# Moving normalisation and layer 1's weights to ScalarE in a four-layer graph attention kernel

## The diff under test

- Layer normalisation goes from VectorE (subtract, multiply) to ScalarE (scale and bias). For this VectorE prepares the negated mean (`shift`) and GpSimd multiplies it by the inverse deviation in a second small step.
- Layer 1's weights max(v r, u) are formed as relu(v r - u) on ScalarE, and VectorE's mask step adds u back.
- Layer 0's denominators are formed as four columns; VectorE takes the reciprocal of 128x4 in place of 128x512, TensorE spreads it over the rows with four transposes (`rden`), and ScalarE copies it out.
- The rows of layers 0 and 1 land by DMA in the buffer in which they are used, and no longer pass through the shared ring of row buffers; that ring has 4 buffers in place of 3, for layers 2 to 4.
- The semaphores of elu are merged, and the order of all five lists is new.

```diff
-TM_RING, NM_RING, F1_RING = 4, 2, 3
+TM_RING, NM_RING, F1_RING = 4, 2, 4
...
     "tensor": """
...
-        ~skip.3 ~~wout.0 ~~wout.1 ~mlp2.0 ~mlp2.1 ~~xT.3 ~~h.3.0 ~~h.3.1 ~~h.3.2 ~~h.3.3 ~~rows.3 ~h.1.0
-        ~h.1.1 ~~score.3 ~h.1.2 ~h.1.3 ~rows.1 ~~heads.3.0.0 ~~heads.3.1.0 ~score.1 ~~heads_n.3.0.0
...
-        ~all_v.2 ~all_v.3 ~heads.2.2.0 ~heads.2.1.1 ~heads.2.2.1 ~heads.2.3.0 den""",
...
+        ~heads.2.2.1 den wide_out.0.0 rden ~heads.2.3.0 skip.0 ~heads.2.3.1 ~heads.2.4.0 ~heads.2.4.1
+        ~heads.2.5.0 ~heads.2.5.1 wide_out.0.1 ~heads.2.6.0 ~heads.2.6.1 ~heads.2.7.0 ~heads.2.7.1
+        wide_out.0.2 ~oT wide_out.0.3 ~wout.0 ~wout.1 mlp2.0 mlp2.1 ~xT.3 ~h.3.0 ~h.3.1 ~h.3.2 ~h.3.3 ~rows.3
+        h.1.0 h.1.1 ~score.3 h.1.2 h.1.3 rows.1 score.1 ~heads.3.0.0 res.0 ~heads_n.3.0.0 ~heads.3.1.0
...
                 def f1(r, l, h):
...
-                    sp.dma_start(f1_rows[f1_slot[job]][:, :], f1_dram[l][h].partition_broadcast(P)).then_inc(
-                        L[l].f1_loaded[h].sem, 16)
+                    out = L[l].stage.zb if l in WIDE else f1_rows[f1_slot[job]]
+                    sp.dma_start(out[:, :], f1_dram[l][h].partition_broadcast(P)).then_inc(L[l].f1_loaded[h].sem, 16)
...
                 def rstd(r, l):
...
                     gp.tensor_tensor(ly.rstd[:, :], ly.ve[:, :], minus_half[:, :], ALU.pow).then_inc(
                         ly.rstd_ready.sem, 1)
+                    gp.wait_ge(ly.rstd_ready.sem, ly.rstd_ready.upto(r, 1))
+                    gp.tensor_tensor(ly.shift[:, :], ly.shift[:, :], ly.rstd[:, :], ALU.mult).then_inc(
+                        ly.rstd_ready.sem, 1)
...
                 def mask(r, t):
-                    dve.tensor_tensor(Bs.pT[:, t, :], Bs.pT[:, t, :], maskT[:, t, :], ALU.mult).then_inc(masked.sem, 1)
+                    dve.scalar_tensor_tensor(out=Bs.pT[:, t, :], in0=Bs.pT[:, t, :], scalar=L[1].u[:, t, 0:1],
+                                             in1=maskT[:, t, :], op0=ALU.add, op1=ALU.mult).then_inc(masked.sem, 1)
...
                 def den(r):
-                    dve.reciprocal(A.rden[:, :], bank(("den",))[:, :]).then_inc(rden_ready.sem, 1)
+                    dve.reciprocal(A.rec[:, :], bank(("den",))[:, 0:NT]).then_inc(rec_ready.sem, 1)
...
-                def norm(r, l):
-                    for t in range(NT):
-                        dve.tensor_scalar(out[:, t, :], ly.stage.t[:, t, :], ly.mv[:, t, 0:1], ly.rstd[:, t:t + 1],
-                                          ALU.subtract, ALU.mult).then_inc(ly.norm_steps.sem, 1)
+                        dve.tensor_scalar(ly.shift[:, :], ly.mv[:, :, 0], -1.0, None, ALU.mult).then_inc(done.sem, 1)
...
+                def norm(r, l):
+                    act.wait_ge(ly.rstd_ready.sem, ly.rstd_ready.upto(r, 2))
+                    for t in range(NT):
+                        act.activation(out[:, t, :], ly.stage.t[:, t, :], ACT.Identity, scale=ly.rstd[:, t:t + 1],
+                                       bias=ly.shift[:, t:t + 1]).then_inc(ly.normed.sem, 1)
...
+                def wide_weights1(r, t):
...
+                    act.activation(Bs.pT[:, t, :], Bs.rb, ACT.Relu, scale=ly.v[:, t, 0:1],
+                                   bias=ly.nu[:, t, 0:1]).then_inc(ly.pT_steps.sem, 1)
...
                 def den(r):
-                    products(("den",), 1, lambda k: ones[:, :], lambda k: A.pT_sum, NODES,
-                             lambda k: pe.wait_ge(pT_summed.sem, pT_summed.upto(r, NT - 1)))
+                    for t in range(NT):
+                        last = pe.matmul(out[:, t:t + 1], A.pT_sum[:, t * P:(t + 1) * P], ones[:, 0:1],
+                                         start=True, stop=True)
+                    end(("den",), last)
+
+                def rden(r):
+                    for t in range(NT):
+                        last = pe.transpose(out[:, t * P:(t + 1) * P], A.rec[:, t:t + 1].broadcast_to([P, P]),
+                                            ident[:, :])
+                    end(("rden",), last)
```

More of the change, by code:

```diff
@@ L31 @@
 STAGE = {0: 0, 1: 1, 2: 1, 3: 2, 4: 2}
-TM_RING, NM_RING, F1_RING = 4, 2, 3
+TM_RING, NM_RING, F1_RING = 4, 2, 4
 SCHEDULE = {
     "sync": """
-        ~~f1.2.7 ~~fw.3 load_x ~load_res ~~~store_y ~~f1.3.0 ~~f1.3.1 ~~f1.3.2 ~~f1.3.3 ~fw.1 ~f1.1.0 ~~fw.4
-        ~~f1.4.0 ~~f1.4.1 ~~f1.4.2 ~fw.2 ~~f1.4.3 ~f1.2.0 fw.0 ~f1.2.1 ~f1.2.2 f1.0.0 ~f1.2.3 ~f1.2.4 ~f1.2.5
-        ~f1.2.6""",
+        load_x ~load_res ~~fw.4 ~~f1.4.0 ~~f1.4.1 ~fw.2 ~~f1.4.2 ~f1.2.0 ~f1.2.1 ~~f1.4.3 fw.0 ~f1.2.2 f1.0.0
+        ~f1.2.3 ~f1.2.4 ~f1.2.5 ~f1.2.6 ~f1.2.7 ~fw.3 ~f1.3.0 ~f1.3.1 fw.1 f1.1.0 ~f1.3.2 ~f1.3.3 ~~store_y""",
@@ L45 @@
[L45 to L49, removed]
@@ L50 @@
-        ~~heads.4.2.1 ~~heads_n.4.1.1 ~~heads_n.4.2.0 ~~heads.4.3.0 ~~heads_n.4.2.1 ~~heads.4.3.1 score.0
-        ~all_v.0 ~all_v.1 ~~heads_n.4.3.0 ~~~skip.4 ~~heads_n.4.3.1 ~heads.2.0.0 ~heads.2.0.1 ~heads.2.1.0
-        ~all_v.2 ~all_v.3 ~heads.2.2.0 ~heads.2.1.1 ~heads.2.2.1 ~heads.2.3.0 den""",
-    "vector": """
[L54 to L76, removed]
@@ L77 @@
-    "scalar": """
[L78 to L83, removed]
+        ~~heads.3.3.0 skip.1 ~~heads_n.3.2.0 ~~heads.3.2.1 ~~heads_n.3.2.1 ~~heads_n.3.3.0 ~~heads_n.3.3.1
@@ new lines @@
+        ~~heads.3.3.1 ~wide_out.1.2 ~res.1 xT.0 ~wide_out.1.3 mlp1.0 mlp1.1 mlp1.2 mlp1.3 ~~xT.4 ~~h.4.0
+        ~~h.4.1 ~~h.4.2 ~~h.4.3 ~xT.2 skip.2 ~~rows.4 ~h.2.0 ~h.2.1 ~~score.4 ~h.2.2 h.0.0 ~h.2.3 h.0.1
+        ~rows.2 h.0.2 ~score.2 h.0.3 ~~heads.4.0.0 ~~heads.4.0.1 ~~heads.4.1.0 ~~heads_n.4.0.0 ~~heads_n.4.0.1
+        ~~heads_n.4.1.0 ~~heads.4.1.1 rows.0 ~~heads.4.2.0 ~~heads_n.4.2.0 ~~heads.4.2.1 ~~heads_n.4.1.1
+        ~~heads_n.4.2.1 score.0 ~all_v.0 ~all_v.1 ~all_v.2 ~all_v.3 ~heads.2.0.0 ~~heads.4.3.0 ~heads.2.0.1
@@ new lines @@
+        wide_out.1.0 ~heads_n.3.0.1 wide_out.1.1 ~heads.3.0.1 ~heads.3.2.0 ~heads.3.1.1 ~heads_n.3.1.0
+        ~heads_n.3.1.1""",
+    "vector": """
+        ~~combine.3.1.0 ~~N.3.3 ~~combine.3.1.1 ~residual1.0.0 ~~combine.3.2.0 ~residual1.0.1 ~~combine.3.2.1
+        ~~combine.3.3.0 ~~combine.3.3.1 ~~quotient.3.0 ~~quotient.3.1 ~divide1.2 ~~residual3.3.0.0
+        ~~residual3.3.0.1 ~~residual3.3.1.0 ~~stats.3.0 ~divide1.3 ~~residual3.3.1.1 ~~stats.3.1 ~~stats.3.2
+        ~~stats.3.3 ~residual1.1.0 ~residual1.1.1 ~residual1.0.2 ~residual1.1.2 ~stats.1.0 ~stats.1.1
+        ~stats.1.2 ~stats.1.3 ~~rows.4.0 ~~rows.4.1 ~~score.4.0 ~~score.4.1 ~~score.4.2 ~~products.4.0
+        ~~products.4.1 ~~rest1.4.0 ~~rest1.4.1 ~~T.4.0 ~score.2.0 ~~T.4.1 ~rows.2.0 ~rows.2.1 ~~N.4.0
+        ~score.2.1 ~score.2.2 ~products.2.0 ~products.2.1 ~rest1.2.0 ~~N.4.1 ~~T.4.2 ~~N.4.2 ~rest1.2.1
+        ~~combine.4.0.0 ~~combine.4.0.1 rows.0.0 rows.0.1 ~~combine.4.1.0 ~~combine.4.1.1 ~~combine.4.2.0
+        score.0.0 ~T.2.0 score.0.1 ~~T.4.3 ~T.2.1 ~~N.4.3 ~~combine.4.2.1 wide_weights.0 wide_weights.1
+        wide_weights.2 ~T.2.2 ~combine.2.0.0 wide_weights.3 ~~combine.4.3.0 ~T.2.3 ~T.2.4 ~~combine.4.3.1
+        ~combine.2.0.1 ~combine.2.0.2 den ~~quotient.4.0 ~~quotient.4.1 ~combine.2.1.0 ~combine.2.1.1
+        ~combine.2.1.2 ~combine.2.2.0 ~combine.2.2.1 ~T.2.5 divide.0 ~combine.2.2.2 ~combine.2.3.0 ~T.2.6
+        ~combine.2.3.1 ~combine.2.3.2 ~combine.2.4.0 ~~residual3.4.0.0 ~combine.2.4.1 ~combine.2.4.2
+        ~combine.2.5.0 ~combine.2.5.1 ~combine.2.5.2 ~T.2.7 divide.1 ~combine.2.6.0 ~combine.2.6.1 fold.0.0
+        ~combine.2.6.2 ~combine.2.7.0 ~combine.2.7.1 ~combine.2.7.2 ~quotient.2.0 ~quotient.2.1 fold.0.1
+        divide.2 ~~residual3.4.1.0 ~~residual3.4.0.1 fold.1.0 fold.2.0 fold.1.1 ~~residual3.4.1.1 divide.3
+        fold.2.1 ~residual2.0 ~stats.2.0 fold.3.0 ~residual2.1 fold.3.1 ~stats.2.1 ~stats.2.2 ~stats.2.3
+        ~~stats.4.0 ~~stats.4.1 ~score.3.0 ~~stats.4.2 ~rows.3.0 ~rows.3.1 ~score.3.1 ~score.3.2 ~products.3.0
+        ~products.3.1 ~rest1.3.0 ~rest1.3.1 rows.1.0 rows.1.1 ~T.3.0 score.1.0 score.1.1 ~N.3.0 ~T.3.1 mask.0
+        mask.1 mask.2 mask.3 ~N.3.1 ~~stats.4.3 ~T.3.2 divide1.0 divide1.1 ~T.3.3 ~combine.3.0.0
+        ~combine.3.0.1 ~N.3.2""",
@@ new lines @@
+    "scalar": """
+        ~~elu.3.0 ~~elu.3.1 xT.0 ~elu.1.1 mlp1.0 mlp1.1 ~~norm.3 mlp1.2 ~~xT.4 mlp1.3 ~~h.4.0 ~norm.1 ~~h.4.1
+        ~~h.4.2 ~~h.4.3 ~xT.2 ~~rows.4 ~h.2.0 ~~exps.4 ~h.2.1 ~h.2.2 ~~step.4.0 ~h.2.3 ~~step.4.1 ~rows.2
+        h.0.0 h.0.1 h.0.2 ~exps.2 ~~step.4.2 h.0.3 ~step.2.0 rows.0 ~~step.4.3 ~step.2.1 exps.0 ~step.2.2
+        ~all_v.0 ~all_v.1 ~all_v.2 ~all_v.3 ~step.2.3 ~step.2.4 ~step.2.5 rden ~step.2.6 ~~elu.4.0 ~step.2.7
+        elu.0.0 elu.0.1 ~~elu.4.1 elu.0.2 ~oT elu.0.3 mlp2.0 ~norm.2 ~xT.3 mlp2.1 ~h.3.0 ~h.3.1 ~h.3.2 ~h.3.3
+        ~rows.3 h.1.0 ~exps.3 h.1.1 h.1.2 h.1.3 ~step.3.0 rows.1 ~step.3.1 exps.1 wide_weights1.0
+        wide_weights1.1 wide_weights1.2 wide_weights1.3 ~step.3.2 ~step.3.3 ~~norm.4 elu.1.0""",
@@ L84 @@
     "gpsimd": """
```

(130 more changed lines are left out.)

21 lines of the change are left out of this document (6 added, 15 removed).

## What the kernel has to compute

```python
x = layernorm(x + L0(x, adj))      # mlp1, attention without mask (layer 0), elu, mlp2, attention with mask (layer 1), elu
x = layernorm(x + L1(x, adj))      # layer 2: 8 heads, prior log(adj), output product
x = layernorm(x + L2(x, adj))      # layer 3: 4 heads, elu
x = layernorm(x + L3(x, adj))      # layer 4: 4 heads, elu

# every attention, for each head:
e = leaky_relu(f1[:, :, None] + f2[:, None, :], 0.2)
e = where(adj > 0, e, NEG_INF)     # not in layer 0
h_out = einsum('bij,bjf->bif', softmax(e, axis=2), h)

def layernorm(x, eps=1e-5):
    return (x - mean(x)) / sqrt(var(x) + eps)
```

## Where the time went without the edit

| | |
|---|---|
| time, median of 3 | 4704.1 us |
| the profiled execution's own time, its span | 4702.05 us, 4700.3 us |
| TensorE busy | 4007.5 us, 85% of the span |
| VectorE busy | 3691.0 us, 79% |
| ScalarE busy | 2599.6 us, 55% |
| GpSimd busy | 925.5 us, 20% |
| chain of waits, by engine | TensorE 52%, VectorE 13%, issue 9%, ScalarE 8%, DMA 7% |
| mean granted TensorE clock | 0.946 of full speed |

### Its profile

One profiled execution on the slowest core, in us unless ns is written; L12 is line 12 of the kernel. 1 busy time (PEld: TensorE's weight loads), 2 busy tenths in 40 slices (PEclk: granted clock), 3 DMA queues, 4 the chain that ended last, 5 costly groups with the idle time before them and its releaser, 6 DMA issues.

```text
span 4700.3 us, 126039 instructions
## 1 busy us (share of the span) xinstructions
PE 4007.5 (85%) x48676; PEld 3096.0 (66%) x48676; DVE 3691.0 (79%) x7308; ACT 2599.6 (55%) x4935; POOL 925.5 (20%) x620
## 2 busy tenths in 40 slices
PE   2888889988888988889888889888889888889974
PEld 1576666766666766666776667666666776666764
DVE  3578887878887877778877878878788877888876
ACT  1455555655555655555655555655555655555652
POOL 0121122221122221121221121221121221121221
PEclk9999999999999999999999999999999999999987
DMA  2011111111111111111111111111111111111110
GB/s 67 23 51 41 46 51 49 38 56 43 44 52 51 36 56 44 38 56 40 47 56 40 42 56 37 50 56 42 40 56 44 44 56 40 42 56 41 46 49 28
DMA packets 145232, 217.29 MB, mean 46 GB/s; under 512 B 17824, under 2 KB 68768, under 8 KB 144608
## 3 DMA queue, kind: packets, MB, share of 16 engines
q1 hardware_dynamic: 144608, 208.59, 13.9%
...
## 4 chain that ended last, share of the span: by engine, by line
PE 52%; DVE 13%; issue 9%; ACT 8%; DMA 7%; SPq 2%; DVEq 0%; ACTq 0%; POOL 0%; POOLq 0%
PE bank L1075 27%; PE bank L1156 15%; DMA f_rows<-f_dram 6%; ACT tm L1024 4%; PE bank L1184 4%; DVE regionB L812 3%; DVE tm L826 3%; PE bank L1067 2%; PE bank L1201 2%; DVE nm L832 2%; ACT rows L976 1%; DVE mx L662 1%; DVE regionC L819 1%; ACT xTB L926 1%; DMA f_dram<-rows 1%
## 5 line engine op out<-in xcount | busy, mean ns | idle before, releaser
L1024 ACT ACTIVATE tm<-f_rows,steep 128x512 bf16<-128x512 f32 x2048 | 1289.1, 711 | 337.4 <-DMA f_rows<-f_dram 195.7
L1156 PE MATMUL bank<-regionC,tm 128*128 128x65 bf16 x12288 | 488.2, 202 | 329.4 <-DVE regionC L819 299.2
L1156 PEld LDWEIGHTS bank<-regionC,tm 128*128 128x128 bf16 x12288 | 456.7, 103 | 346.0 <-DVE regionC L819 274.1
L589 POOL TENSOR_TENSOR regionC<-regionC 128x520 bf16<-128x520 f32 x256 | 381.0, 1508 | 1057.3 <-DVE regionC L819 1057.3
L583 POOL TENSOR_TENSOR rstd<-ve,minus_half 128x4 f32<-128x4 f32 x128 | 141.6, 1106 | 2130.9 <-DVE ve L791 2130.9
L1075 PE MATMUL bank<-regionA 128*128 128x512 f32 x1024 | 485.6, 624 | 73.3 <-DVE rec L876 70.6
L826 DVE TENSOR_TENSOR tm<-tm,maskT 128x2048 bf16<-128x2048 bf16 x256 | 354.4, 1384 | 217.8 <-ACT tm L1024 215.4
L1156 PE MATMUL bank<-regionC,nm 128*128 128x65 bf16 x12288 | 459.4, 196 | 53.3 <-DVE nm L832 52.8
L1156 PEld LDWEIGHTS bank<-regionC,nm 128*128 128x128 bf16 x12288 | 422.4, 99 | 68.8 <-issue 43.6
L1075 PE MATMUL bank<-wx,regionA 128*128 128x256 f32 (+1 forms) x2048 | 462.5, 381 | 0.8 <-ACT regionA L930 0.8
L1156 PEld LDWEIGHTS bank<-regionB,tm 128*128 128x128 bf16 x12288 | 402.6, 97 | 41.8 <-issue 35.1
...
## 6 DMA issues: line engine op xcount, KB each, us to landing
...
f_dram<-rows SPq DMA_DIRECT2D x64, 2.0 KB
```

What stands on the lines that cost most here:

```text
L589: gp.tensor_tensor(flat(x2, t), flat(x1, t), upper(x1, t), ALU.subtract).then_inc(L[l].rest2_ready.sem, 1)
L1024: act.activation(tm[tm_slot[job]][:, t, :], f1_rows[f1_slot["f1", l, h]][:, :], ACT.Relu, scale=STEEP, bias=L[l].steep[:, t, h:h + 1]).the ...
L1156: last = pe.matmul(out[:, t * n:(t + 1) * n], w[:, j, t * P:(t + 1) * P], x, start=(t == 0 and j == 0 and part == 0), stop=(t == NT - 1 an ...
```

## Measured

Slower: a run takes 1.2% more time than it did.

The change makes the kernel slower: 4756.84 us (median of 4 runs, 4754.96 to 4765.62) against 4698.85 us, a ratio of 1.0122 with a 95% interval of [1.0086, 1.0157]. The forecast of 4590 us had the wrong sign.

The account below looks back on a forecast made before the run. TensorE was taken to set the pace, busy for 85% of the span; waits of 3.08 and 1.04 us less some 0.5 us of added work gave 3.6 us a pass, 115 us over 32, so 4704 became about 4590 us, range 4460 to 4730.

Parts of the forecast that it names:

- the 3.08 us wait: TensorE's idle time ahead of layer 0's output products, read as waiting for VectorE's work before the long reciprocal; 3.08 us should go.
- the forecast's 4.1 us: TensorE waits expected to go in each pass: 3.08 us ahead of layer 0's output products and 1.04 us in layer 4.
- a ring without a seam: The steady stage was taken to repeat one pass of its lists for each of 32 graphs, with no term for jumps.
- The forecast's gain: Whole kernel: the two TensorE waits less some 0.5 us of added small products, 3.6 us a pass, 115 us over 32.
- a wait that the forecast left unchanged: TensorE's 9.58 us ahead of layer 3's first head, left because the first map still needs DRAM, ScalarE's steps and VectorE's minimum.
- 1.04 us of which the forecast had counted rightly: TensorE's wait for a negative map in layer 4, put down to VectorE; 1.04 us should go.
- 11 forecast: VectorE's relief in each pass: 3.4 us of reciprocal, 5.5 us of normalisation and 2.2 us of layer 1's weights.
- 8 to 10 forecast: ScalarE's added us a pass, on top of 81: four weight pieces, a row copy at most and sixteen normalisation pieces.
- 0.5 forecast: TensorE's added work in each pass: some 0.5 us of small products.
- The second GpSimd step: In each of four normalisations, about 1.1 us; if transposes slip 3 us a pass net, about 4800 us; slower had chance 0.18.

## Review

### Why the prediction was wrong

**The main cause.** The changed kernel took 4757 us against 4699 us beside it, where 4590 us had been forecast. The relaid lists moved the loop's boundary, where every engine jumps back to the top of its list, from between layer 0's denominator and its output products into the middle of layer 3's maps, and a jump costs more there. Measured against the same lists with the loop unrolled, it costs 8.9 us a pass in the changed kernel and 4.7 us in the old one. Without any loop the changed kernel takes 4507 us and the old one 4588 us: the change itself is a gain of 81 us, and the jumps take it back and more, 250 us after the change against 126 us before it. With only the boundary moved to where the old kernel had it, the changed kernel took 4657 us against 4714 us for the old one beside it. With the old kernel's boundary moved into layer 3, and nothing else, that one rose to 4826 us.

**The step that failed: the 3.08 us wait.** The forecast read 3.08 us of TensorE's idle time in each pass, ahead of layer 0's output products, as VectorE's lateness and counted it as gained. It was the pause of the jump: in the old kernel's first passes, which stand outside the loop, no wait follows the denominator, and none does with the loop unrolled. So 3 of the forecast's 4.1 us could not be earned by relieving VectorE. The wait left that place only because the boundary did, and where the boundary went TensorE paused for 4.35 + 2.04 us. The row itself misled, as it named a VectorE instruction as releaser. VectorE was just behind its own jump. In that pass of the old kernel:

```profile
2035.95 1.51 DVE L714 TENSOR_SCALAR regionA<-zbA,v,u 128x512 f32<-128x512 f32 x1
...
2044.11 0.30 DVE L864 TENSOR_TENSOR vhB<-bank,qB 128x132 f32<-128x132 f32 x1 [2.15 <-issue]
```

By the code, the output products need layer 0's weights, of which the last (L714) was ready at 2037.5 us, and a bank that VectorE had emptied at 2027.7 us. Both lie before the jump, and TensorE went on only at 2045.11 us.

**The term that was left out.** The forecast took the lists as a ring without a seam, and never asked where the new lists begin. In the loop the mean pass took 143.3 us after and 141.1 us before; with the loop unrolled 134.1 us after and 137.0 us before. The forecast's gain was 3.6 us a pass, and without a jump about 3 us did come. That the two lie close is luck: the 3.08 us had no part in it, and most of it came from a wait that the forecast left unchanged, as told below.

**Why a jump costs more there.** Only part of this is shown. In both kernels with the boundary in layer 3, TensorE pauses twice: it starts again with a handful of short products (12 in one, 22 in the other, done in under 1 us) and stops for another 2 us, in the middle of a step of 32 products that waits for nothing. At the old place eight long products follow, and there is one pause. Over the whole run the pauses of the old kernel at its jump add up to 2.7 us a jump at the old place (70.6 us in 26 of them) and to 5.9 us in layer 3 (158.7 us in 27 jumps); that is 3.2 of the 4.1 us by which its jump grew. Behind the pause the granted clock is low at both places, so it does not tell them apart: in windows of 5 us it is 0.50 to 0.58 in layer 3 and 0.50 at the denominator in the changed kernel, 0.51 and 0.66 in the old one. VectorE's own jump does not hold TensorE there: in both kernels TensorE's first product in layer 3 needed a bank that had been emptied before VectorE jumped. What makes TensorE stop a second time stays open; moving one engine's boundary alone was not tried.

The Trainium skill, in "Runtime: NRT & Kernel Launch", section "Instruction fetch mechanics", states that instructions are fetched ahead only in sequence, and that a taken branch to a target outside the current window has to fetch it by DMA first. The trace agrees that the engines stand still at the jump: VectorE stood for 2.95 us and TensorE for 4.35 and 2.04 us, and without jumps 250 us went. The profiles also show that a loop fetches more: their two queues for instructions moved 7.68 + 2.46 MB in the changed kernel and 6.37 + 1.13 MB with its loop unrolled, 7.19 + 1.52 MB and 6.34 + 1.11 MB in the old one. No trace here times a single fetch, and the amount does not explain the place: the old kernel cut in layer 3 moved 9.15 MB and the changed one cut at the denominator 9.60 MB, at 8.8 and 5.6 us a jump.

**Layer 3's first wait.** Ahead of layer 3's first head TensorE waits 9.58 us in the old kernel, and the forecast left that as it was. It shrank to 6.86 us in three parts; with no loop in either kernel it was 9.14 us in the old lists and 4.62 + 1.29 + 0.64 = 6.55 us in the new ones. This is 2.6 us of the 122 / 32 = 3.8 us a pass by which TensorE's idle time fell without a loop, so the larger part of the gain. Layer 4's waits for its maps, 1.04 us of which the forecast had counted rightly, went too. Which of the moves shortened the first wait was not tested.

**Sizes.** VectorE lost 10.5 us a pass, 11 forecast. ScalarE gained 11.5 us, 8 to 10 forecast: a normalisation piece of 256 columns took 0.589 us, hardly less than an exponential over 512 (0.63 us), where half of that had been assumed, and a weight piece took 0.80 us in place of 0.63 us. The Trainium skill, in "ScalarE: Activation LUTs", section "What ACT_TABLE_LOAD costs", prices an activation at 186 ns + 0.833 ns a column and about 93 ns for each per-partition operand; with scale and bias as operands that is an estimate of 585 ns, and the trace agrees (589 ns). TensorE's added work, with the loop unrolled in both kernels, was 41 us over the span, 1.3 us a pass, 0.5 forecast. None of these decides the sign. The second GpSimd step, by which the forecast most feared a loss, took 0.26 us where 1.1 us had been allowed, and in the changed kernel TensorE waits 0.82 us a pass for a normalisation on ScalarE.
